# A routed four-layer block on one core: first weights loaded and split in two pieces, one input block split on other engines, two scalar chains one slot sooner

### What is the reference?

```python
# x: 32 samples x 128 tokens x 128 features (4096 tokens)
x = x + ffn0(cond0(x, cond))
x = x + ffn1(cond1(x, cond))
# cond0: per SAMPLE a gate from the means of token segments picks 2 of 4 experts (128-512-128, gelu);
#        their masked outputs, weighted, are added to a shared expert (sw1, sw2)
gate_scores = softmax(gate_logits); topk_w, topk_i = top_k(gate_scores, 2)
out = sum_e w_be[:, e] * mask[e] * (gelu(x @ ew1[e] + eb1[e]) @ ew2[e] + eb2[e]); cond0 = out + shared
# ffn0: 8 experts per TOKEN, all computed, weights = router_probs * gate_weights, normalised
ffn0 = sum_e cw_e * ((silu(h @ w_gate[e]) * (h @ w_up[e])) @ w_down[e])
# cond1: 2 shared experts, and 2 of 8 routed experts per TOKEN
s = sigmoid([x, t] @ W_router.T); topk_idx = top_k(s + router_bias, 2)
cond1 = (shared + sum_e gates[e] * (gelu(x @ r_w1[e].T) @ r_w2[e].T)) / 4
# ffn1: low rank
ffn1 = gelu((x @ U1) @ V1 + b1) @ U2 @ V2 + b2
```

### What does the change do?

- The first 512 columns of the first layer's weights come by two transfers (128 and 384 columns) issued by ScalarE; the other 512 stay with SyncE. High and low parts of the first 128 columns are made apart, and the first item waits for these alone.
- The two matmuls on zeros have 512 and 448 columns instead of 512 each.
- The high part of the fifth block (`XH[:, 4]`) is made by ScalarE and its low part by VectorE at slot 12, instead of both by GpSimd at slot 7.
- The table of indices is made at slot 17 instead of 18.
- The steps of the first half's choice stand in slots 0 to 7, 9 and 10 after its start, where before slot 4 was left free and they ended at 11.

```diff
@@ -206,6 +206,8 @@
         f_sm, f_sm2, f_pack = sem("f_sm"), sem("f_sm2"), sem("f_pack")
         f_st = [sem("f_st0"), sem("f_st1")]
         f_wa = [sem(f"f_wa{i}") for i in range(5)]
+        f_tile = sem("f_tile")
+        s_tile_hi, s_tile_lo = sem("s_tile_hi"), sem("s_tile_lo")
         f_scr = [[sem(f"f_scr{i}{g}") for g in range(2)] for i in range(2)]
         f_cw = [sem("f_cw0"), sem("f_cw1")]
         f_first = [sem(f"f_first{i}") for i in range(NBLK)]
@@ -289,7 +291,7 @@
                 soft_at.setdefault(t + slot, []).append((g, step))
         exp_a = {t + 1: g for t, g in soft_a.items()}
 
-        pick = [[lag_b[3] + 1 + i for i in (0, 1, 2, 3, 5, 6, 7, 8, 10, 11)],
+        pick = [[lag_b[3] + 1 + i for i in (0, 1, 2, 3, 4, 5, 6, 7, 9, 10)],
                 [pos["S", 2, 0, 0].k + i for i in (0, 1, 2, 3, 4, 5, 6, 7, 9, 10)]]
         pick_at = {}
         for g in range(2):
@@ -307,10 +309,10 @@
         for t, (i, h) in split_wa.items():
             spilled.setdefault(t + 2, []).append((i, h))
         first_load = 19
-        split_x = {0: (2, 3), 7: (4,), 17: (5,)}
-
-        g_in, g_best, g_top, g_exp, g_sort, g_count, g_key, g_past, g_table = 9, 10, 11, 12, 13, 13, 14, 15, 18
-        g_index, g_sum, g_gate, g_both, g_gates, g_weight = 18, 20, 21, 22, 24, 25
+        split_x, split_x4 = {0: (2, 3), 17: (5,)}, 12
+
+        g_in, g_best, g_top, g_exp, g_sort, g_count, g_key, g_past, g_table = 9, 10, 11, 12, 13, 13, 14, 15, 17
+        g_index, g_sum, g_gate, g_both, g_gates, g_weight = 17, 20, 21, 22, 24, 25
         split_end = {pos["G", g, 0, 2].k: s for g, s in ((2, (6, 0)), (3, (6, 1)), (7, (7, 0)), (8, (7, 1)))}
 
         split_g = {pos["G", g - 1, 0, 2 if g == 2 else 0].k if g else pos["G", 0, 0, 0].k - 1: g for g in range(NGRP)}
@@ -630,9 +632,8 @@
 
         def sync_program(e):
             e.dma_start(XT[:, 0, :], x_d[:, 0:BLK]).then_inc(f_x[0], 16)
-            e.dma_start(stage_a[0][:, 0:512], wa_d[:, 0:512]).then_inc(f_wa[0], 16)
+            e.dma_start(stage_a[0][:, 512:AW], wa_d[:, 512:AW]).then_inc(f_wa[1], 16)
             e.dma_start(sm[:, 0:SOON], small_d[:, 0:SOON]).then_inc(f_sm, 16)
-            e.dma_start(stage_a[0][:, 512:AW], wa_d[:, 512:AW]).then_inc(f_wa[1], 16)
             for b in range(1, NBLK):
                 e.dma_start(XT[:, b, :], x_d[:, b * BLK:(b + 1) * BLK]).then_inc(f_x[b], 16)
             e.dma_start(stage_a[1], wa_d[:, AW:2 * AW]).then_inc(f_st[1], 16)
@@ -781,7 +782,8 @@
         def tensor_program(e):
             e.wait_ge(s_zero, 1)
             for i in range(WARM):
-                mm = e.matmul(ps[NZ - 1][:, :], AC[:, 4 * FRONT, :], block_sums(FRONT), start=i == 0, stop=i == WARM - 1)
+                n = BLK - 64 * i
+                mm = e.matmul(ps[NZ - 1][:, 0:n], AC[:, 4 * FRONT, :], block_sums(FRONT)[:, 0:n], start=True, stop=True)
             mm.then_inc(s_warm, 1)
             for k in range(slots):
                 if k == g_in:
@@ -909,8 +911,8 @@
                 o = zb[z % NZ][:, 0:it.cols]
                 wh, wl = up_weights(it, j)
                 fresh = it.f == 0 and j == 0 and it.ex == 0
-                if it.kind == "A" and it.blk == 0 and it.f == 0:
-                    e.wait_ge(s_wa_hi, 1)
+                if it.kind == "A" and it.blk == 0 and it.f < 2:
+                    e.wait_ge(*((s_wa_hi, 1) if it.f else (s_tile_hi, 1)))
                 if it.kind == "G" and it.f == 0:
                     e.wait_ge(s_g_hi, it.blk + 1)
                     e.wait_ge(f_gu[it.blk % NR], 16 * (it.blk // NR + 1))
@@ -929,8 +931,8 @@
                 if fresh and it.kind == "S":
                     e.wait_ge(s_b_hi, it.blk + 1)
                 e.matmul(o, wh, tokens(it, 0), start=True, stop=False)
-                if it.kind == "A" and it.blk == 0 and it.f == 0:
-                    e.wait_ge(s_wa0_lo, 1)
+                if it.kind == "A" and it.blk == 0 and it.f < 2:
+                    e.wait_ge(*((s_wa0_lo, 1) if it.f else (s_tile_lo, 1)))
                 if it.kind == "B" and it.blk == 0 and it.f == 0:
                     e.wait_ge(*w_lo.of(("B", it.ex, j)))
                 e.matmul(o, wl, tokens(it, 0), start=False, stop=False)
@@ -993,12 +995,16 @@
             e.matmul(bk[:, 0:n], wh, HL[:, hs, 0:n], start=False, stop=it.last).then_inc(s_down, 1)
 
         def scalar_program(e):
+            e.dma_start(stage_a[0][:, 0:P], wa_d[:, 0:P]).then_inc(f_tile, 16)
+            e.dma_start(stage_a[0][:, P:512], wa_d[:, P:512]).then_inc(f_wa[0], 16)
             e.wait_ge(s_zero, 1)
             e.activation(q1[0:NB, :], AC[0:NB, 4 * FRONT, :], ACT.Gelu_apprx_tanh)
-            for h in range(2):
-                c = slice(h * 512, h * 512 + 512)
-                e.wait_ge(f_wa[h], 16)
-                e.activation(expert_weights(0, h)[0], stage_a[0][:, c], ACT.Copy).then_inc(s_wa_hi, 1)
+            e.wait_ge(f_tile, 16)
+            e.activation(WAS[:, 0, 0, 0:P], stage_a[0][:, 0:P], ACT.Copy).then_inc(s_tile_hi, 1)
+            e.wait_ge(f_wa[0], 16)
+            e.activation(WAS[:, 0, 0, P:512], stage_a[0][:, P:512], ACT.Copy).then_inc(s_wa_hi, 1)
+            e.wait_ge(f_wa[1], 16)
+            e.activation(WAS[:, 1, 0, :], stage_a[0][:, 512:AW], ACT.Copy).then_inc(s_wa_hi, 1)
             e.wait_ge(f_sm, 16)
             e.activation(sc[:, :], S("cond"), ACT.Tanh, scale=0.5).then_inc(s_tanh, 1)
             e.activation(Wseg[:, 0, :], S("gw")[:, 0:4], ACT.Copy, scale=1.0 / 128).then_inc(s_gw, 1)
@@ -1008,6 +1014,10 @@
                 if k == g_exp:
                     e.wait_ge(s_ein, 1)
                     e.activation(small4[0:NB, 5, :], small4[0:NB, 4, :], ACT.Tanh, scale=0.5).then_inc(s_exp, 1)
+                if k == split_x4:
+                    e.wait_ge(f_x[4], 16)
+                    e.wait_ge(s_x_hi, 4)
+                    e.activation(XH[:, 4, :], XT[:, 4, :], ACT.Copy).then_inc(s_x_hi, 1)
                 if k in split_a:
                     b = split_a[k]
                     e.wait_ge(*acc_a(b))
@@ -1426,15 +1436,22 @@
 
             e.wait_ge(f_x[0], 16)
             e.tensor_copy(XH[:, 0, :], XT[:, 0, :]).then_inc(s_x_hi, 1)
+            e.wait_ge(s_tile_hi, 1)
+            e.tensor_tensor(WAS[:, 0, 1, 0:P], stage_a[0][:, 0:P], WAS[:, 0, 0, 0:P].bitcast(F32),
+                            ALU.subtract).then_inc(s_tile_lo, 1)
             e.wait_ge(s_x_hi, 1)
             e.tensor_tensor(XL[:, 0, :], XT[:, 0, :], XH[:, 0, :].bitcast(F32), ALU.subtract).then_inc(s_x_lo0, 1)
             e.wait_ge(s_wa_hi, 1)
-            wh, wl = expert_weights(0, 0)
-            e.tensor_tensor(wl, stage_a[0][:, 0:512], wh.bitcast(F32), ALU.subtract).then_inc(s_wa0_lo, 1)
+            e.tensor_tensor(WAS[:, 0, 1, P:512], stage_a[0][:, P:512], WAS[:, 0, 0, P:512].bitcast(F32),
+                            ALU.subtract).then_inc(s_wa0_lo, 1)
             e.wait_ge(f_x[1], 16)
             e.tensor_copy(XH[:, 1, :], XT[:, 1, :]).then_inc(s_x_hi, 1)
             for k in range(slots):
                 gates(k)
+                if k == split_x4:
+                    e.wait_ge(s_x_hi, 5)
+                    e.wait_ge(s_x_lo, 3)
+                    e.tensor_tensor(XL[:, 4, :], XT[:, 4, :], XH[:, 4, :].bitcast(F32), ALU.subtract).then_inc(s_x_lo, 1)
                 if k in split_a:
                     b = split_a[k]
                     e.wait_ge(s_a_hi, b + 1)
@@ -1595,6 +1612,9 @@
                     e.tensor_tensor(wl, stage_a[i][:, c], wh.bitcast(F32), ALU.subtract).then_inc(s_wa_lo, 1)
                 for b in split_x.get(k, ()):
                     e.wait_ge(f_x[b], 16)
+                    if b == 5:
+                        e.wait_ge(s_x_hi, 5)
+                        e.wait_ge(s_x_lo, 4)
                     e.tensor_copy(XH[:, b, :], XT[:, b, :]).then_inc(s_x_hi, 1)
                     e.wait_ge(s_x_hi, b + 1)
                     e.tensor_tensor(XL[:, b, :], XT[:, b, :], XH[:, b, :].bitcast(F32), ALU.subtract).then_inc(s_x_lo, 1)
```

### What does the profiler show before the change?

The page is one execution under the profiler, slowest core; times in us unless marked ns, Lnnn a source line. Parts: engine busy times, 40 slices in busy tenths (PEclk is TensorE's granted clock), DMA queues, the critical chain, the costliest instruction groups (busy, mean ns, idle before and its releaser), DMA issues.

```text
span 887.9 us, 12606 instructions
## 1 busy us (share of the span) xinstructions
PE 871.9 (98%) x3838; PEld 692.1 (78%) x3838; DVE 680.2 (77%) x1089; ACT 573.7 (65%) x1029; POOL 408.1 (46%) x381
## 2 busy tenths in 40 slices
PE   8999999999999999999999999999999999999997
PEld 5778788777888888888888888888888876777774
DVE  7867777769789786686686686686665887998987
ACT  6888888765555455555555555555555677989896
POOL 7547784125256352252352352352324426754462
PEclk9999999999999999999999999999999999999999
DMA  9588982024023112012012012011010049582700
GB/s 307 179 288 283 316 279 80 1 86 134 19 78 110 37 48 83 1 47 83 1 48 83 1 48 83 0 48 48 1 47 1 1 104 204 109 184 46 168 25 35
DMA packets 36403, 83.21 MB, mean 94 GB/s; under 512 B 4464, under 2 KB 14320, under 8 KB 34544
## 3 DMA queue, kind: packets, MB, share of 16 engines
q1 hardware_dynamic: 36336, 82.42, 30.8%
HBM read 71.39 MB, written 6.83 MB: 88 GB/s over the span
## 4 chain that ended last, share of the span: by engine, by line
PE 82%; DVE 6%; ACT 4%; issue 3%; DMA 2%; SPq 2%; POOL 1%; DVEq 0%; ACTq 0%; POOLq 0%
PE ps L931 17%; PE ps L950 17%; PE ps L936 17%; PE ps L991 9%; PE ps L993 9%; PE ps L986 9%; DVE HL L1571 2%; SPq L657 1%; PE ps L973 1%; PE ps L971 1%; DMA ST<-scratch 1%; ACT HH L1083 1%; DVE Hf L1558 1%; POOL HL L1663 1%; DMA GWU<-expert_up 1%
## 5 line engine op out<-in xcount | busy, mean ns | idle before, releaser
L1077 ACT ACTIVATE Sg<-ps 128x512 f32<-128x512 f32 x288 | 171.8, 597 | 243.5 <-PE ps L950 243.1
L1551 DVE TENSOR_TENSOR Hf<-ps,Sg 128x512 f32<-128x512 f32 x288 | 198.0, 688 | 148.4 <-ACT Sg L1077 93.5
L1663 POOL TENSOR_TENSOR HL<-Hf,HH 128x512 fp32r<-128x512 f32 x135 | 180.4, 1343 | 172.2 <-ACT HH L1083 154.9
L1083 ACT ACTIVATE HH<-Hf 128x512 fp32r<-128x512 f32 x346 | 216.4, 625 | 21.1 <-DVE Hf L1551 12.9
L1571 DVE TENSOR_TENSOR HL<-Hf,HH 128x512 fp32r<-128x512 f32 x243 | 216.5, 891 | 4.3 <-ACT HH L1083 3.2
L931 PE MATMUL ps<-XHL,WBH 128*128 128x512 f32 x512 | 203.6, 398 | 1.5 <-DVE Hf L1551 1.5
L950 PE MATMUL ps<-XHL,WBH 128*128 128x512 f32 x512 | 202.1, 395 | 0.0
L936 PE MATMUL ps<-XHL,WBL 128*128 128x512 f32 x512 | 202.0, 395 | 0.0
L1678 POOL TENSOR_TENSOR XT<-XT,TMP 128x512 f32<-128x512 f32 x64 | 84.2, 1316 | 226.6 <-DVE TMP L1425 226.4
L931 PEld LDWEIGHTS ps<-XHL,WBH 128*128 128x128 f32 x512 | 96.0, 188 | 26.2 <-DVE Hf L1551 3.2
L950 PEld LDWEIGHTS ps<-XHL,WBH 128*128 128x128 f32 x512 | 96.0, 188 | 23.1
(11 more groups left out here) (256 smaller groups left out, 1331.1 us busy)
## 6 DMA issues: line engine op xcount, KB each, us to landing
CWB<-scratch SPq DMA_DIRECT2D x14, 1024.0 KB, 4.6
GWD<-expert_down SPq DMA_DIRECT2D x21, 576.5 KB, 4.5
GWU<-expert_up SPq DMA_DIRECT2D x21, 514.0 KB, 5.3
CWB<-scratch SPq DMA_DIRECT2D x40, 256.0 KB, 5.7
ST<-in_wb_dram SPq DMA_DIRECT2D x8, 768.0 KB, 6.2
ST<-scratch SPq DMA_DIRECT2D x24, 256.0 KB, 9.2
GX<-XT SPq DMA_DIRECT2D x68, 64.0 KB, 2.8
XT<-in_x_dram SPq DMA_DIRECT2D x8, 256.0 KB, 5.1
```

Of the source, the lines that this page charges most:

```text
L1077: e.activation(Sg[:, it.n % NG, :], zb[z % NZ][:, :], ACT.Silu).then_inc(s_act, 1)
L1083: e.activation(HH[:, it.n % NH, 0:it.cols], hidden_place(it), ACT.Copy).then_inc(s_hi_act, 1)
L1551: e.tensor_tensor(Hf[:, it.n % NS, :], zb[z % NZ][:, :], Sg[:, it.n % NG, :], ALU.mult).then_inc(s_prod, 1)
L1663: e.tensor_tensor(HL[:, it.n % NH, :], Hf[:, it.n % NS, :], HH[:, it.n % NH, :].bitcast(F32), ALU.subtract).then_inc(s_lo_pool, 1)
```

### How fast was the old version?

| what | value |
|---|---|
| time before, median of 3 | 889.26 us (888.4 to 889.9) |
| the profiled execution | 889.82 us, span 887.9 us |
| PE busy in the span | 871.9 us (98%) |
| DVE, ACT, POOL busy | 680.2, 573.7, 408.1 us |
| window 5.10 to 10.35 us | PE busy 4.74 of 5.25, DVE 4.58; matmuls of 512 columns start 0.43 us apart |
| window 24 to 36 us | PE busy 12.00 of 12.00, DVE 10.98, ACT 9.14, POOL 8.15; matmuls start 0.23 us apart |
| window 50 to 62 us | PE busy 10.44 of 12.00 |
| window 206 to 690 us | PE busy 484.00 of 484.00 |
| window 690 to 716 us | PE busy 25.91 of 26.00, DVE 22.72 |
| window 716 to 766 us | PE busy 47.21 of 50.00 |

### What was predicted before the run?

TensorE, busy 98% of the span, was taken as the bound, so only its waits at three places could be won: 0.6 + 0.7 + 0.8 - 0.1 = 2.0 us off 889.26, so 887.2 us, range 885.5 to 889.2.

### What happened to the run time?

New time over old: 0.9955, so close to no change.

| series | kernel before | changed kernel | ratio, 95% interval |
|---|---|---|---|
| first, 6 runs each | 888.58 us (887.51 to 889.90) | 884.69 us (884.02 to 885.74) | 0.9955 [0.9942, 0.9969] |
| later, the same two files, 25 and 10 runs | 886.80 us (885.23 to 888.98) | 884.75 us (884.05 to 885.66) | 0.9979 [0.9969, 0.9988] |

The second belongs to the experiments. The changed kernel takes the same time in both; it is the kernel before that moved by 1.8 us. The later series ran on two chips (29 more runs of the kernel before on the second had a median of 887.21 us); which chip the first series had is not on record.

What follows compares the result with a forecast made beforehand.

Steps and rivals of the forecast that it cites:

- Head: Start of the kernel: 128 columns of weights apart let the first matmul start near 4.9 instead of 5.61 us; gain 0.6 us.
- Table: Index written at 34.93 us comes one slot sooner, so up weights arrive sooner; gain 0.7 of TensorE's 1.25 us wait.
- Block five: Its low part adds 0.69 us to VectorE, nearly full there, taking part of the 1.2 us from the earlier index.
- Choice: Scratch store at 716.29 us goes out some 2 us sooner, shortening VectorE's 1.02 and TensorE's 1.39 us waits; gain 0.8 us.
- denser steps on VectorE: At the choice, the denser steps may cost 0.1 us, taken off the sum of gains.
- The way to slower: Head: fewer zeros prolong slow matmuls, costing 2.2 us, crowded VectorE 0.7, only 0.6 won: 891.5 us; chance of slower 0.07.

### Why the sum of the gains was about right and the time was not

The forecast was 887.2 us, three gains that sum to 2.0 us taken off 889.26, with a range of 885.5 to 889.2. Measured: 884.69 us, 3.9 us below the 888.58 of the kernel before in the same series.

**Main cause of the measured outcome.** Two things add up. The first is the change, 2.05 us by the better sampled comparison (884.75 against 886.80 us, ratio 0.9979 [0.9969, 0.9988]). In the traces TensorE's last matmul starts at 878.4 us in both runs of the changed kernel and at 881.0 in two further runs of the kernel before, 2.5 us apart. The second is the sample of the kernel before: its six runs in that series had a median of 888.6 us, 1.4 to 1.8 above the medians of 29 and 25 later runs of the same file (887.2 and 886.8). The one trace that the forecast was read from, a run of 889.82 us beside those six, had the matmul rate's rise from 1.2 to 2.4 GHz at about 10.3 us; two more traced runs of the file had it before 5.6. From the late one to the early ones the last matmul moved from 884.13 to 881.0 us. That the six runs had a late rise too was not seen, and chance alone hardly explains them: none was below 887.51 us, while 39 of the 54 later runs were. None of those 54 has a span over 886.6 us, where that trace has 887.9. Why they were slow stays open; the later series ran on two chips, and the chip of the first is not on record.

**The base, 889.26 us, is the step that failed.** It was the median of three runs, all near the upper end, and the forecast took the trace beside them as fixed but for three waits of TensorE. It had no term for the slow stretch of matmuls ending sooner, which in that trace lasts until 10.3 us and in two others of the same file ends before 5.6, with the last matmul 3.1 us earlier. 2.0 us off the typical 887.0 would have given 885.0. So the sum of 2.0 us against 2.05 says less than it seems to: its terms were read from a trace with waits that most runs of the file may not have.

**Head, 0.6 us forecast, by an earlier first matmul.** The first matmul started at 4.75 to 4.95 us in all six traces with the new head, as forecast (4.9), though by other parts than said: the small piece took 0.31 us to round, half and not a quarter of 0.63, and it came after the tokens, not before (taken up on landing at 4.37 us, the tokens at 4.18). The size was set too small if anything: with the head alone put back the time rose by 0.8 us (885.55 against 884.75) or 1.35 (against 884.20, the changed kernel with full zeros in the same series), and the new head alone in the kernel before took 885.44 against 886.80, 1.4 us less. The ratios behind these medians have intervals of plus or minus 0.9 us. Where that gain sits is not shown: with the head alone added, TensorE reached the first layer's routing at 150.40 us against 150.32 and 150.51 without it.

**Table, 0.7 us forecast, from a wait of 1.25 us for up weights.** The reason did not hold. Two further traces of the kernel before have no wait for up weights at all: that wait, read as a property of the kernel, belonged to the one late-rise run, where SyncE issued its first gathered load at 36.58 us instead of 35.1. With the table alone put back the kernel took 885.96 us, 1.2 more (1.8 against full zeros), so the slot is worth something, but by a path that is not shown. Between the table of gates and the routing the changed kernel needs 108.8 us against 109.2 and 109.7, yet with the table put back that stretch stayed at 108.7. Its trace lost 1.8 us ahead of the table of gates: 0.7 us by a block of tokens that landed late, and a wait of 0.77 us at 30.8 behind a step of VectorE (the low part of block five) that took 1.35 us and 0.67 in the other five traces that have it.

**Block five, no term of its own.** The forecast counted only what its low part adds to VectorE. The stretch from the table of gates to the routing is 108.7 to 108.8 us in all six traces with the block off GpSimd and 109.2 to 110.5 in the five with it on GpSimd. So the move may hold the 0.4 us or more that the table was to bring there; it was never put back alone, so this is not shown.

**Choice, 0.8 us forecast.** With the choice alone put back the time rose by 0.7 us (885.46 against 884.75; 1.3 against full zeros). The stretch from the first layer's routing to the last layer takes 606.5 us with it put back and 605.6 to 605.7 in all five traces with the new slots; in the other traces with the old slots it is 606.1 to 607.0, and 607.6 in the late one. The path was as said: store, broadcast loads, VectorE, and then ScalarE's table load, behind which TensorE waits 0.77 us in the new slots and 0.95 to 1.61 in the old. The 0.1 us for denser steps on VectorE did not show: the stretch from the routing to the last layer is 0.8 us shorter, the forecast gain without that deduction.

**The parts together.** Put back one at a time they cost 0.8, 1.2 and 0.7 us, 2.7 in all, more than the 2.05 of the whole change; against full zeros 4.4. So they overlap, or the difference between two series is in them. Whether the head needs the earlier table is open too: TensorE reached the routing at 150.4 us with the head alone, at 150.7 with the changed kernel's head alone put back (in a run whose rise was late) and at 149.0 with all changed, but three early-rise runs of the old table's code differ by 0.9 us at that place (150.32 to 151.18).

**The way to slower**, a late rise caused by fewer zeros, did not come: with both matmuls on zeros full the time was 884.20 us, and all six traces with the new head rise before 7.6 us. The forecast had the price of a late rise right in kind, 2.2 us where 3.1 were seen, but put it on the wrong kernel: it was already in the trace of before.

### What carries over to other kernels?

- Before a gain of 0.2% is laid against a base, trace the kernel before more than once. A wait seen in a single trace may be that run's: here 1.6 us of waits for up weights were in one trace and in neither of two others.
- Compare traces by stretches between the same instructions, and look first at how far a stretch moves with the same code. From the table of gates to the routing six traces agreed within 0.13 us; from the routing to the last layer four early-rise traces of the same code differed by 0.85 us, as much as the part that was to be measured.
- A part of a change that was never put back alone can hold what another part is credited with: here the move of block five.

### What did the runs show of the hardware?

- The moment of the rise is not fixed by what stands in the file. In three traces of the kernel before the weight loads fell from 0.33 to 0.19 us at about 10.3, by 5.18 and by 5.53 us, after the same zeros from 1.32 us on; in the last of these the matmuls on zeros already ended 0.30 us sooner. The trace with the late rise is 3.1 us later at the last matmul: 1.3 us up to 42 us, 1.1 us from there to the routing of the first layer (with 1.6 us of waits for up weights), and 0.8 us to the start of the last layer. That the late rise caused all three is not shown. The Trainium skill, "TensorE: Matmul & The Clock Gate", Part 1, says that the monitor's window runs freely and does not start anew with the kernel, so the transition lies differently from run to run. These traces agree that it moves, by about 5 us; the same section puts the scatter at plus or minus 500 ns, and the measurement decides.
- A rise 2 us sooner need not pay. With full zeros the rate was up by 4.84 us and TensorE came to the table of gates at 40.29 us; in the two traces of the changed kernel it was up at about 7.3 us, and the table came at 40.20 and 40.31.
- The changed kernel's sixteen runs span 1.7 us (884.0 to 885.7) and the kernel before's sixty, in the three series, span 4.7 (885.2 to 889.9). The six traces of the new head rise between 3.19 and 7.55 us, and two of the five with the old head at about 10.3. Whether the new head keeps the late rise away, or six traces were too few to meet it, stays open.
- The profile's granted clock was 1.00 in the stretch from 5.10 to 10.35 us while 512-column matmuls started 0.43 us apart, the pace of 1.2 GHz. In the first microseconds the spacing and the length of the weight loads tell the level, the column does not.
- A 256 KB block of tokens may land later in one run than in another of nearly the same kernel: with the table put back VectorE took block 1 at 7.38 us after a wait of 0.69, in the changed kernel at 6.55 without one, and TensorE was 0.7 us behind at the next item.
